# A two-layer decoder on eight cores: cross attention's tensors fetched inside the recurrence, and zeros in the second cross attention's unread products

## The diff under test

A new object, made ahead of the first attention, owns an area of 128 x 6144 f32 that serves the recurrence as `dots`. Its last columns take the mask and the context, which SyncE fetches once it has queued the recurrence's last rows and the coefficients between blocks have been laid out; below them lie the six small tensors, fetched once the last products with those coefficients are added. The first cross attention no longer issues these loads; it places `k_spread` and `probsT` in the rest of the area. In the second cross attention, the unread product's streamed operand is a broadcast column of zeros in place of the matrix of ones.

```diff
@@ -73,6 +73,7 @@
 
 SEMAPHORES = 256
+EARLY_ROOM = 2 * (T - 32) * B * 16
 
 class Section:
@@ -133,10 +134,42 @@
     return ap.unsqueeze(axis).broadcast_to(shape[:axis] + [count] + shape[axis:])
 
+class EarlyWeights:
+
+
+    NAMES = ("c0_mask_col", "head_rows8", "c0_bias_qk", "c0_w_qk", "c0_wv", "c0_bias_v")
+
+    def __init__(self, nc, stack, g):
+        s = Section(nc, stack, "early")
+        self.dram = g.dram
+        self.room = s.sb("room", [P, EARLY_ROOM])
+        self.loaded = s.sem("loaded")
+        self.all = 16 * (len(self.NAMES) + 2)
+        end = EARLY_ROOM
+        self.mask, self.ctx = (self.room[:, end - i * B * D:end - (i - 1) * B * D].rearrange("p (b d) -> p b d", b=B) for i in (1, 2))
+        end -= 2 * B * D
+        self.tensors = {}
+        for name in self.NAMES:
+            shape = list(g.dram[name].shape)
+            size = int(np.prod(shape[1:]))
+            view = self.room[0:shape[0], end - size:end]
+            self.tensors[name] = view if len(shape) == 2 else view.rearrange("p (a b) -> p a b", a=shape[1])
+            end -= size
+        self.lowest = end
+
+    def load_context(self, sp):
+        sp.dma_start(self.mask, self.dram["c0_mask"].partition_broadcast(P)).then_inc(self.loaded, 16)
+        sp.dma_start(self.ctx, self.dram["ctx_2048"].rearrange("b t d -> t b d")).then_inc(self.loaded, 16)
+
+    def load_tensors(self, sp):
+        for name, tensor in self.tensors.items():
+            sp.dma_start(tensor, self.dram[name]).then_inc(self.loaded, 16)
+
+
 class Weights:
 
-    def __init__(self, nc, stack, g):
+    def __init__(self, nc, stack, g, early):
         s = self.section = Section(nc, stack, "w")
         d = g.dram
         self.moe_gate = s.sb("moe_gate", [P, KT, MOE_TILES * P])
@@ -148,13 +181,12 @@
         def tensors(names):
             return {name: s.sb(name, list(d[name].shape)) for name in names}
 
-        self.cross0 = tensors(("c0_mask_col", "head_rows8", "c0_bias_qk", "c0_w_qk", "c0_wv", "c0_bias_v"))
-        self.cross0_mask = s.sb("c0_mask", [P, B, D])
-        self.ctx = s.sb("ctx", [P, B, D])
+        self.cross0, self.cross0_mask, self.ctx = early.tensors, early.mask, early.ctx
+        self.cross0_loaded, self.cross0_all, self.room = early.loaded, early.all, early.room[:, 0:early.lowest]
         self.attn1 = tensors(("a1_wq", "a1_wk", "a1_wv", "a1_wo", "a1_bias_qk", "a1_bias_vo", "cos_sin", "head_rows16"))
         self.cross1 = tensors(("c1_wq", "c1_wk", "c1_wv", "c1_wo", "c1_bias_o", "ctxT"))
         self.pad_int = s.sb("pad_int", [P, B, T], I32)
-        self.cross0_loaded, self.scales_loaded = s.sem("cross0_loaded"), s.sem("scales_loaded")
+        self.scales_loaded = s.sem("scales_loaded")
         self.attn1_loaded, self.cross1_loaded, self.moe_loaded = (s.sem(f"{k}_loaded") for k in ("attn1", "cross1", "moe"))
         self.cross1["head_rows8"] = self.cross0["head_rows8"]
         self.dram = d
@@ -162,12 +194,6 @@
     def load(self, sp, tensors, loaded):
         for name, tensor in tensors.items():
             sp.dma_start(tensor[:], self.dram[name]).then_inc(loaded, 16)
-
-    def load_cross0(self, sp):
-        sp.dma_start(self.cross0_mask[:], self.dram["c0_mask"].partition_broadcast(P)).then_inc(self.cross0_loaded, 16)
-        self.load(sp, self.cross0, self.cross0_loaded)
-        sp.dma_start(self.ctx[:, :, :], self.dram["ctx_2048"].rearrange("b t d -> t b d")).then_inc(self.cross0_loaded, 16)
-        self.cross0_all = 16 * (len(self.cross0) + 2)
 
     def load_layer1(self, sp):
         self.load(sp, self.attn1, self.attn1_loaded)
@@ -183,7 +209,7 @@
         self.moe_all = 16 * 4
 
-def layer0_attention(nc, g):
+def layer0_attention(nc, g, early):
 
@@ -228,7 +254,7 @@
         vb = s.sb("vb", [P, 2, H, T])
         decay = s.sb("decay", [P, 2, H, T])
         gate = s.sb("gate", [P, 2, H, T])
-        dots = s.sb("dots", [P, LANES, 2, FAR])
+        dots = early.room[:, :].rearrange("p (l c j) -> p l c j", l=LANES, c=2)
         past = s.sb("past", [P, 2, H, T])
         rows = s.sb("rows", [P, DEPTH, N, 2, N * LANES])
         head_mask = s.sb("head_mask", [P, H])
@@ -493,10 +519,14 @@
                     for src, to in {DEPTH: [(1, 2), (0, 2)], DEPTH + 1: [(2, 3), (1, 3)], DEPTH + 2: [(0, 3)]}.get(n, ()):
                         lay_far(src, to)
 
+                wait_far_laid(sp)
+                early.load_context(sp)
                 far_psum.wait(sp, BLOCKS - 1)
                 far_out.wait(sp, 2 * (BLOCKS - 1))
                 reduced.wait(sp, reduced_before(PER_BLOCK * (BLOCKS - 1) + 6))
                 wo_loaded.rise(sp.dma_start(wo, g.dram["a0_wo"]))
+                far_added.wait(sp, PER_BLOCK * (BLOCKS - 1))
+                early.load_tensors(sp)
                 for p in range(2):
                     sp.wait_ge(w_loaded[p].sem, 16 * (H // 2))
                 for k in range(1, BLOCKS):
@@ -1413,14 +1443,14 @@
         probs_more = probs_more.rearrange("p (i d) -> p i d", i=UNIT_HEADS)
         probs = [s.sb("probs", [P, UNIT_HEADS, S]), probs_more]
         qT = s.sb("qT", [P, B, D])
-        k_spread = s.sb("k_spread", [P, B, PER_BLOCK, S])
+        k_spread = w.room[:, 0:B * PER_BLOCK * S].rearrange("p (n k s) -> p n k s", n=B, k=PER_BLOCK)
         mask_scale = s.sb("mask_scale", [P, B, S])
         mask_big = s.sb("mask_big", [P, 2, B])
         minus_big = s.sb("minus_big", [P, 1])
         xn = s.sb("xn", [P, B, D])
         low = s.sb("low", [P, 2, UNIT_HEADS])
         sums = s.sb("sums", [P, B, 2, HEADS])
-        probsT = s.sb("probsT", [P, 2, UNIT_HEADS, 2, T])
+        probsT = w.room[:, B * PER_BLOCK * S:][:, 0:4 * UNIT_HEADS * T].rearrange("p (u h c t) -> p u h c t", u=2, h=UNIT_HEADS, c=2)
         recip = s.sb("recip", [P, B, 2, HEADS])
         recip_wide = s.sb("recip_wide", [P, B, 2, P])
         recipT = s.sb("recipT", [P, B, D])
@@ -1448,7 +1478,6 @@
             @block.sync
             def _(sp):
                 sp.sem_clear(retired)
-                w.load_cross0(sp)
                 sp.wait_ge(w.cross0_loaded, w.cross0_all)
                 for k in range(3):
                     for r in range(8):
@@ -1901,7 +1930,7 @@
 
                 def unread(bank):
 
-                    pe.matmul(bank[:, 2 * T:4 * T], g.ident[:, :], bcast(g.ones[:, :], 1, 2), start=True, stop=True)
+                    pe.matmul(bank[:, 2 * T:4 * T], g.ident[:, :], g.zero[:, 0:1].broadcast_to([P, 2 * T]), start=True, stop=True)
 
                 def scores(u):
                     n, c, pair, first = UNITS[u]
@@ -2260,6 +2289,7 @@
         g.ident = s.sb("ident", [P, P])
         g.ones = s.sb("ones", [P, P])
         g.eps = s.sb("eps", [P, 1])
+        g.zero = s.sb("zero", [P, 1])
         g.minus_half = s.sb("minus_half", [P, B])
 
         g.moe_down = s.sb("moe_down", [P, MOE_TILES, D])
@@ -2280,12 +2310,14 @@
             def _(dve):
                 dve.memset(g.ones[:, :], 1.0).then_inc(constants_set, 1)
                 dve.memset(g.eps[:, :], EPS).then_inc(constants_set, 1)
+                dve.memset(g.zero[:, :], 0.0).then_inc(constants_set, 1)
                 dve.memset(g.minus_half[:, :], -0.5).then_inc(constants_set, 1)
-                dve.wait_ge(constants_set, 3)
-
-        retired = layer0_attention(nc, g)
+                dve.wait_ge(constants_set, 4)
+
+        early = EarlyWeights(nc, st, g)
+        retired = layer0_attention(nc, g, early)
         with ExitStack() as late:
-            w = Weights(nc, late, g)
+            w = Weights(nc, late, g, early)
             with ExitStack() as mid:
                 m = Section(nc, mid, "mlp")
                 g.mlp_gate = m.sb("gate", [P, KT, MLP_DIM])
```

## The computation

```python
x = x + gated_delta_rule(layernorm(x))                  # 16 heads of 128, a recurrence over 128 tokens, out @ Wo.T
# first cross attention: the 256 channels of x and ctx are its "time", the 128 tokens its channels
q, k, v = Wq @ xn + bq, Wk @ ctx + bk, Wv @ ctx + bv     # 16 heads of 8
dot = mask * (q . k / sqrt(8)) - (1 - mask) * 1e6
x = x + (softmax(dot) * mask) @ v
x = x + gelu_mlp_4bit(layernorm(x))                      # 2048 hidden
x = x + causal_attention(layernorm(x))                   # 16 heads of 16
q = xn @ w_q.T; k = ctx @ w_k.T; v = ctx @ w_v.T         # second cross attention: 32 heads of 8, 8 groups, causal
x = x + softmax(q . k / sqrt(8)) v @ w_o.T + b_o
x = x + moe(layernorm(x))                                # 16 experts, top 4, one shared
```

## Where the time went without the edit

| | us |
|---|---|
| median of 3 runs | 744.67 (739.35 to 770.9) |
| the profiled execution's own time | 735.7 |
| span of its slowest core (3) | 733.8 |
| spans of the 8 cores | 726.8 to 733.8 |
| TensorE busy | 611.7 (83%) |
| VectorE busy | 404.4 (55%) |
| ScalarE busy | 279.3 (38%) |
| GpSimd busy | 212.4 (29%) |

### Its profile

One profiled execution on the slowest core, in us unless ns is written; L12 is line 12 of the kernel. 1 busy time (PEld: TensorE's weight loads), 2 busy tenths in 40 slices (PEclk: granted clock), 3 DMA queues, 4 the chain that ended last, 5 costly groups with the idle time before them and its releaser, 6 DMA issues. The chain is left out here.

```text
span 733.8 us, 10810 instructions; the slowest of 8 cores (726.8 to 733.8 us)
## 1 busy us (share of the span) xinstructions
PE 611.7 (83%) x3708; PEld 435.5 (59%) x3708; DVE 404.4 (55%) x1272; ACT 279.3 (38%) x790; POOL 212.4 (29%) x343
## 2 busy tenths in 40 slices
PE   2999998777888878987668979699787896299997
PEld 1777775545646646755455545588545553277775
DVE  3686666578787798679323575311364673332222
ACT  1665564514613723533305566311061662111110
POOL 0133445855676597252010660000101000000000
PEclk9999998698577798578695798799868999599999
DMA  5334441656212212123019700492000000000000
GB/s 119 112 116 148 130 150 45 136 88 145 88 57 87 87 59 87 58 82 119 1 40 138 201 1 2 188 335 80 1 1 1 1 2 9 19 0 1 1 0 15
DMA packets 29072, 54.06 MB, mean 74 GB/s; under 512 B 17973, under 2 KB 19895, under 8 KB 27960
## 3 DMA queue, kind: packets, MB, share of 16 engines
q1 hardware_dynamic: 29018, 53.37, 25.5%
HBM read 50.47 MB, written 1.44 MB: 71 GB/s over the span
## 5 line engine op out<-in xcount | busy, mean ns | idle before, releaser
L534 DVE SCALAR_TENSOR_TENSOR a_acc<-bank,a_scalars,a_acc 128x254 f32<-128x254 f32 (+2 forms) x144 | 59.2, 471 | 30.9 <-ACT a_acc L955 30.6
L1117 PE MATMUL bank<-a_xnT,a_wbuf 128*128 128x256 f32 x320 | 74.1, 388 | 0.0
L1117 PEld LDWEIGHTS bank<-a_xnT,a_wbuf 128*128 128x128 f32 x320 | 61.7, 195 | 9.7 <-issue 1.5
L1153 PEld LDWEIGHTS bank<-a_head,a_beta 128*128 128x128 f32 x256 | 43.6, 250 | 5.3 <-DVE a_head L706 4.0
L2123 DVE TENSOR_TENSOR e_hidden<-e_gated,bank 128x256 f32<-128x256 f32 x28 | 11.8, 421 | 63.3 <-PE bank L2184 63.3
L1153 PE MATMUL bank<-a_head,a_beta 128*128 128x128 f32 (+3 forms) x256 | 42.7, 324 | 1.6 <-DVE a_head L706 1.6
L2139 ACT ACTIVATE e_gated<-bank 128x256 f32<-128x256 f32 x28 | 10.8, 384 | 73.6 <-PE bank L2176 71.4
L769 POOL TENSOR_TENSOR a_head<-a_head,a_beta 128x256 f32<-128x256 f32 x16 | 12.9, 807 | 78.1 <-ACT a_head L973 78.1
L2190 PE MATMUL bank<-g_moe_down,e_hidden 128*128 128x256 f32 x112 | 31.4, 404 | 0.5 <-DVE e_hidden L2123 0.5
L1192 PE MATMUL bank<-a_spread_near,a_xn 64*128 64x128 f32 (+1 forms) x128 | 26.5, 508 | 5.9 <-ACT a_xn L1014 5.0
L2176 PE MATMUL bank<-e_xnT,w_moe_gate 128*128 128x256 f32 x112 | 30.7, 398 | 0.0
(11 more groups left out here) (319 smaller groups left out, 1475.4 us busy)
## 6 DMA issues: line engine op xcount, KB each, us to landing
a_rows<-near_groups SPq DMA_DIRECT2D x30, 512.0 KB, 3.8
a_wbuf<-in_a_w SPq DMA_DIRECT2D x16, 640.0 KB, 5.1
w_moe_gate<-in_e_wg SPq DMA_DIRECT2D x1, 3584.0 KB, 12.7
w_moe_up<-in_e_wu SPq DMA_DIRECT2D x1, 3584.0 KB, 23.1
g_moe_down<-in_e_wd SPq DMA_DIRECT2D x1, 3584.0 KB, 33.1
a_far_dots<-in_m_codes SPq DMA_DIRECT2D x8, 384.0 KB, 5.9
w_moe_gate<-in_m_scales SPq DMA_DIRECT2D x24, 128.0 KB, 9.2
a_dots<-in_a_wo SPq DMA_DIRECT2D x1, 2048.0 KB, 7.5
```

Source lines behind the costliest of these rows:

```text
L534: conv_step.rise(dve.scalar_tensor_tensor(acc[p][:, c, :, late:], bank[:, :, 0:T - late], scalar(h, 4 * c + j), acc[p][:, c, :, late:], AL ...
L1117: ins = pe.matmul(o, w[:, c, i * P:(i + 1) * P], xnT[:, c, :], start=(c == 0), stop=(c == KT - 1))
L1153: return pe.matmul(o, centring, rhs, start=first, stop=last)
```

## Forecast, written ahead of the run

At the first cross attention's start the kernel was taken as bound by a transfer, not an engine. 7.1 us of wait plus 3 us of clock made 10 us: from 744.7 to 734.5 us, range 725 to 743.

## Measured

The edit saved 0.63% of the run time.

| | us |
|---|---|
| kernel before, median of 20 runs | 742.38 |
| changed kernel, median of 20 runs | 737.37 (from 734.21) |
| ratio changed / before | 0.9937, 95% interval 0.9922 to 0.9952 |
| the profiled execution's own time; span of its slowest core (4) | 739.48; 737.7 |

The change gives 4.7 us (0.63% of 742.4), half of the forecast. The medians are of all 20 executions, a few of them slow ones with a lower clock on one die, while the ratio goes by the fast ones alone, which is why it gives 4.7 us and not 5.0. The two profiled executions by themselves do not show the gain: the changed kernel's span is 3.9 us longer (737.7 and 733.8), and its recurrence in the first attention 3.2 us longer on the mean, where the same recurrence takes 212 to 224 us from core to core in these traces.

The account below looks back on a forecast made before the run.

Parts of the forecast that it names:

- The removed wait: At the first cross attention's start, TensorE's context work waits 7.1 us for the last load; loading ahead starts the stage 7.1 us sooner.
- the earlier loads cost nothing: The loads' earlier home costs little, as the DMA engines are at a share of 0.02 before the block begins.
- The clock term: First cross attention: without the wait TensorE's clock may drop later or never; up to 10 us, even chances, counted 3 us.
- Nothing behind it is tied to the old start: Behind the first cross attention's start, later work moves up too, the scale loads queued behind the moved loads included.
- The zeros were counted as nothing: Unread products keep their size, 32 of 380 ns before; zeros stream as many columns as ones, so no gain counted.
- The strongest way to slower: If zeros do not keep the clock at 1.00, 33 us from 574.5 could double: about 765 us; slower by over 2%: 0.04.

## Afterwards

### Why the prediction was right in direction and twice too large

The forecast was 734.5 us, 10 us less, as 7.1 us of a removed wait and 3 us of TensorE clock. Measured: 4.7 us less (ratio 0.9937, 0.9922 to 0.9952). The range, 725 to 743 us, held the time of 737.4 us. That the time came closer to its forecast than the gain did is luck: the forecast started from 744.7 us, 2.3 us above the 742.4 that the kernel before measured over 20 executions.

**The main cause.** Issuing the eight loads inside the recurrence works as forecast at the start of the first cross attention, and VectorE's exclusion by GpSimd takes more than half of it away in the middle. Counted from the first attention's end, mean of 8 cores, the first scores come 10.2 us sooner (17.3 to 7.1 us) and VectorE reaches the widening of the softmax's reciprocals, a pair of instructions that spread them over the columns, 11.2 us sooner (52.3 to 41.1). There it stops until GpSimd has finished 12 multiplications for the next MLP: the pair of widenings takes 10.5 us where it took 3.4. At its end 4.1 us of gain are left (55.7 to 51.6), at the block's end 3.7 (86.7 to 83.0). With GpSimd's run split so that neither the widening nor the addition to x falls into it, the changed kernel's block took 68.9 us and its ratio to the kernel before was 0.9738.

**The removed wait (forecast 7.1 us): right.** TensorE waited 7.1 us on core 3, 6.7 to 7.8 on the others, for the context; now it begins 6.3 us sooner after the first attention's end (0.3 in place of 6.7 us). That the earlier loads cost nothing was judged by a DMA share of 0.02 at 375 to 380 us, which is not where they went: on core 3 they are issued from 332 to 355 us. It held all the same: with the loads put back at the block's start the recurrence took 219.7 us, with them early 217.0 to 220.4.

**The clock term (forecast 3 us, at even chances): right at the start, lost again behind it.** The products up to the first scores take 5.6 us in place of 9.6, as they run before the clock falls; 6.3 and 4.0 us make the 10.2. The time at the lower clock in the kernel before was put at about 28 us from the rows of core 3; its first stretch was 30.7 us there, and up to 37.5 on the others. In the changed kernel that stretch was 13.7 to 20.5 us. But in both kernels a second stretch comes with VectorE's stall, and it grew with the stall, from 6.8 to 10.2 us to 13.7 to 17.1. Over the whole block the lower clock lasted 41.4 us before, 33.3 in the changed kernel and 16.2 with GpSimd's run split.

**"Nothing behind it is tied to the old start": the step that failed.** The forecast let all later work move up with the loads. GpSimd's 12 multiplications, 2.0 us each, start when the MLP's scale loads have landed. Those loads did begin 6.1 us sooner (0.5 us after the block's start in place of 6.6), but took a little longer, and GpSimd's run ended 5.0 us sooner, 51.3 us after the start in place of 56.3. VectorE's widening may only run when GpSimd lets it. In the kernel before it arrived 4 us before that end and the pair took 3.4 us, 2.9 more than its own 0.5. Brought forward by 11.2 us it arrived 10.2 us before the end, and waited for all of it. The Trainium skill, "SBUF — State Buffer", section "Who interferes with whom", says that a `tensor_scalar` can enter a mode that uses the port pair shared with GpSimd, and that an instruction with two SBUF inputs contends with a GpSimd instruction that reads SBUF, the later one blocking fully. The traces agree: the widening grew from 0.28 us to 12.3 at most in the changed kernel, and the addition with both inputs in SBUF from 0.42 to 15.2 with GpSimd's run held back to the widening, while the product with one input in PSUM stayed at 0.41 us in the middle of that run.

**What the prediction left out: 32 bytes.** The zeros were counted as nothing. As a product's operand they are nothing: with ones again the kernel stood at 0.9953 (0.9933 to 0.9974), not to be told from 0.9937. But the column's place in memory moved GpSimd's inputs from multiples of 64 bytes to 32 beyond. Before, VectorE got its turn after one multiplication on seven of the 8 cores. In the kernels with the shift, wherever the widening or the addition to x met the multiplications it waited for the whole rest of the run, on every core. With all tensors between the constants and the MLP's weights moved back by 32 bytes, the pair took 3.4 us, the block 75.9 and the ratio was 0.9866 (0.9843 to 0.9888): 0.0134 of 741.35 us is 9.9 us. So without the 32 bytes the change gives about what was forecast, and the shift cost the other half. That 9.9 meets the forecast's 10 so closely is in part luck, as the sum had no term for the collision and its 3 us of clock were a middle between nothing and 10. That the shift acts through GpSimd's inputs, and by what means, is not shown: it is inferred from the addresses and from 2.02 us a multiplication in place of 2.05 to 2.08. On core 3 of the kernel before, VectorE waited for the rest of the run (5.4 us) without the shift, so something beside it decides as well.

**What the early fetch is worth.** It depends on this collision: 5.6 us of the block in the shifted layout (88.6 with the loads late, 83.0 early), 10.8 in the other (86.7 and 75.9), 12.8 with GpSimd kept nearly or wholly out of VectorE's way (81.7 with its run held back to the widening in the kernel before, 68.9 with it split in the changed one; these are different edits, and the ratios are 0.9914 and 0.9738, 13 us apart).

**The strongest way to slower** (zeros let the clock drop in the second cross attention) did not come: 1.00 from 580 to 600 us as before.

### What to carry to other kernels

When a change brings an engine forward, list what the other engines do at its new time, and look for VectorE and GpSimd reading SBUF together: such a stall stands inside the instruction's duration, so compare minimum and maximum of a group and do not look for it among the waits. A background job of many GpSimd instructions can be cut so that it pauses where VectorE needs the memory. Where it is cut matters: held back as a whole to the widening, it met the addition to x instead, and the changed kernel's gain was gone (1.0011). Here one wait on a semaphore between the fifth and the sixth multiplication brought more than the early fetch had by itself (from 0.9937 to 0.9738, after 1 to 0.9937). A new small constant can move the alignment of everything allocated after it: put it into an existing tensor, or look at the addresses.

### What the runs showed of the hardware

- VectorE can be shut out for much longer than one GpSimd instruction. With GpSimd's inputs 32 bytes past a multiple of 64, an addition of 0.42 us took 15.0 to 15.2 us on all 8 cores, over seven multiplications of 2.05 us; in the kernel before, with them on a multiple and other addresses changed too, it took 1.1 us, up to the end of the one in progress. With the tensors moved back by the 32 bytes, the pair of widenings took 3.4 us in place of 10.5. The Trainium skill, "SBUF — State Buffer", section "SBUF: two separate sides", has the shared pair held for the whole instruction; the 1.1 us agree, the 15.2 us go past one instruction, and there the measurement decides. The shift is not the only condition: on one core of the kernel before, with the inputs on a multiple, a widening of 0.28 us took 5.4 us, to the end of the run.
- The stall costs more than its length: 10.0 us less of it shortened the block by 14.1, with the lower TensorE clock lasting 16.2 us of the block in place of 33.3 (mean of 8 cores), and a clock from 420 to 440 us of 1.00 in place of 0.77 on core 3.
- Zeros and ones streamed through TensorE took the same time (382 and 380 ns) at the same clock, 1.00. The Trainium skill, "TensorE: Matmul & The Clock Gate", section "Seeing it yourself", says that neither all-zero nor all-ones operands trip the chip's current limit; that the two behaved alike agrees with it, and no run here streamed other values in their place.
